# Selective scan: the next chunk's preparation, the copy of y and the sums put at later states

## What was changed

The lists of work are reordered; no instruction is added or removed. On TensorE the step product goes from the third to the fifth state (n == 4), the transposes of b and x to the thirteenth and fourteenth, those of y to the ninth and tenth; the new chunk's first sum moves from n == 3 to n == 4, and n == 5 makes two sums. On ScalarE both decays of a state come ahead of the scaled x; keeping the projection, the copy of y, the step's parts, its exponential and logarithm, and keeping b and the first half of x stand at n == 2, 4, 6, 8 and 12, the second half of x at 13. On GpSimd the step times u, and on VectorE the additions to y and the end of the step, move back by one or two states.

```diff
--- before.py
+++ after.py
@@ -578,24 +578,27 @@
                     drive(c, 0)
                     drive(c, 1)
                 for n in range(NS):
-                    if not c.first and n in (6, 7):
-                        turn_y(Before(c), n - 6)
+                    if not c.first and n in (8, 9):
+                        turn_y(Before(c), n - 8)
                     if nxt:
                         if n == 0:
                             project(nxt)
-                        if n == 2:
+                        if n == 4:
                             step_product(nxt, 0)
                             step_product(nxt, 1)
-                        if n == 9:
+                        if n == 12:
                             turn_b(nxt)
-                        if n in (10, 11):
-                            turn_x(nxt, n - 10)
+                            turn_x(nxt, 0)
+                        if n == 13:
+                            turn_x(nxt, 1)
                     of, at = following(c, nxt, n + 2)
                     if of:
                         drive(of, at)
-                    if n >= 3:
-                        sum_y(c, n - 3)
-                    elif not c.first:
+                    if n == 5:
+                        sum_y(c, 1)
+                    if n >= 4:
+                        sum_y(c, n - 3 if n > 4 else 0)
+                    if n < 3 and not c.first:
                         sum_y(Before(c), NS + n - 3)
                 if c.last:
                     sum_y(c, NS - 3)
@@ -672,7 +675,7 @@
                 act.copy(y_tok[:, :, :], p_y[:, :, :]).then_inc(s["y_kept"], 1)
 
             act.preload_act_table_set("natural_log_exp_and_others")
-            preparation = {1: keep_projection, 4: step_parts, 11: keep_b}
+            preparation = {2: keep_projection, 6: step_parts, 12: keep_b}
 
             def body(c, nxt):
                 if c.first:
@@ -692,21 +695,21 @@
                     of, at = following(c, nxt, n + 2)
                     if of:
                         decays(of, at, 0)
+                        decays(of, at, 1)
+                    if nxt and n == 13:
+                        keep_x(nxt, 1)
                     of, at = following(c, nxt, n + 3)
                     if of and at % 2 == 0:
                         times_b(of, at)
-                    of, at = following(c, nxt, n + 2)
-                    if of:
-                        decays(of, at, 1)
-                    if n == 2 and not c.first:
+                    if n == 4 and not c.first:
                         keep_y(Before(c))
                     if nxt and n in preparation:
                         preparation[n](nxt)
-                    if nxt and n == 6:
+                    if nxt and n == 8:
                         step_exp(nxt)
                         step_ln(nxt)
-                    if nxt and n in (10, 12):
-                        keep_x(nxt, n // 2 - 5)
+                    if nxt and n == 12:
+                        keep_x(nxt, 0)
                 if c.last:
                     keep_y(c)
 
@@ -736,7 +739,7 @@
                     step_times_u(c)
                 for n in range(NS):
                     times_c(c, n)
-                    if nxt and n == 8:
+                    if nxt and n == 9:
                         step_times_u(nxt)
 
             chunk_stream(pool, b, body)
@@ -785,9 +788,9 @@
                     begin_y(1)
                 for n in range(NS):
                     scan(c, n, 0)
-                    if n in (7, 9) and not c.first:
-                        add_y(Before(c), n // 2 - 3)
-                    if nxt and n == 8:
+                    if n in (9, 11) and not c.first:
+                        add_y(Before(c), n // 2 - 4)
+                    if nxt and n == 10:
                         finish_step(nxt)
                     scan(c, n, 1)
                 if c.last:
```

## What the kernel has to compute

```python
u_t  = scan-ordered convolution output, delta = softplus(dt_proj @ x_proj + bias)
def step(h, inp):
    ut, dt, bt, ct = inp
    dA = jnp.exp(dt[..., None] * A4)
    h = dA * h + (dt * ut)[..., None] * bt[:, :, None, :]
    y = jnp.einsum('bkdn,bkn->bkd', h, ct)
    return (h, y)
```

## Baseline

| | |
|---|---|
| median of 3 runs | 6469.61 us (6468.99 to 6470.73) |
| profiled execution | 6459.43 us, span 6457.4 us |
| busy: PE, DVE, ACT, POOL | 5707.8, 4501.1, 3163.5, 2772.3 us |
| scans (L764, DVE) | 1792 with a carry, 1260 ns each |
| products by c (L728, POOL) | 1024, 2376 ns each |
| decays (L658, ACT) | 2048, 717 ns each |

### One profiled run, no edit

The page is one execution under the profiler, slowest core; times in us unless marked ns, Lnnn a source line. Parts: engine busy times, 40 slices in busy tenths (PEclk is TensorE's granted clock), DMA queues, the critical chain, the costliest instruction groups (busy, mean ns, idle before and its releaser), DMA issues. The chain is left out here.

```text
span 6457.4 us, 129054 instructions
## 1 busy us (share of the span) xinstructions
PE 5707.8 (88%) x41691; PEld 5078.4 (79%) x41691; DVE 4501.1 (70%) x6434; ACT 3163.5 (49%) x5994; POOL 2772.3 (43%) x1648
## 2 busy tenths in 40 slices
PE   7799899999789999999996527999999989999998
PEld 5688888888668888888884325888888878888887
DVE  2798989889618989898995653556555565555664
ACT  2688888888638888888883211111111111111110
POOL 1699899999518999999992000000000000000000
PEclk8899999999889999999998868999999999999999
DMA  2455455555415555555552135777766676677775
GB/s 93 111 137 142 134 139 138 139 137 138 136 46 132 137 139 138 138 138 139 138 138 69 32 83 150 150 152 154 152 150 141 150 170 143 148 148 149 153 152 143
DMA packets 1098935, 858.20 MB, mean 133 GB/s; under 512 B 305622, under 2 KB 1021238, under 8 KB 1064374
## 3 DMA queue, kind: packets, MB, share of 16 engines
q1 hardware_dynamic: 1097974, 844.72, 54.1%
q10 hardware_dynamic: 720, 10.49, 0.4%
HBM read 811.50 MB, written 43.55 MB: 132 GB/s over the span
## 5 line engine op out<-in xcount | busy, mean ns | idle before, releaser
L728 POOL TENSOR_TENSOR read<-state,c_wide 128x1024 f32<-128x1024 f32 x1024 | 2419.3, 2376 | 293.4 <-DVE state L764 155.9
L764 DVE TENSOR_TENSOR_SCAN state<-decay,carry,p_drive 128x512 f32<-128x512 f32 x1792 | 2147.9, 1260 | 209.5 <-ACT decay L658 93.5
L1649 PE MATMUL p_y<-window,x_high 128*128 128x256 f32 x7936 | 1494.7, 286 | 0.0
L658 ACT ACTIVATE decay<-step,a_neg 128x512 f32<-128x512 f32 x2048 | 1401.7, 717 | 123.4 <-DVE state L764 114.5
L1713 ACT COPY term_blocks<-p_s 128x256 f32<-128x256 f32 x832 | 309.9, 372 | 2157.5 <-PE p_s L1649 2157.5
L1649 PEld LDWEIGHTS p_y<-window,x_high 128*128 128x128 f32 x7936 | 1242.6, 191 | 0.0
L1649 PE MATMUL p_y<-window,x_low 128*128 128x256 f32 x3968 | 1132.0, 285 | 0.0
L553 PE MATMUL p_y<-ident,read 128*128 128x128 f32 x8192 | 1061.4, 273 | 3.6 <-POOL read L728 3.6
L542 PE MATMUL p_drive<-diag_b,xu_tok 128*128 128x128 f32 x8192 | 1007.0, 276 | 2.3 <-DVE state L764 2.3
L542 PEld LDWEIGHTS p_drive<-diag_b,xu_tok 128*128 128x128 f32 x8192 | 962.5, 193 | 3.5 <-DVE state L764 2.7
L553 PEld LDWEIGHTS p_y<-ident,read 128*128 128x128 f32 x8192 | 929.2, 141 | 4.5 <-POOL read L728 4.5
(11 more groups left out here) (249 smaller groups left out, 5398.8 us busy)
## 6 DMA issues: line engine op xcount, KB each, us to landing
c_wide<-c_scratch SPq DMA_DIRECT2D x256, 1024.0 KB, 4.8
window<-taps_scratch SPq DMA_DIRECT2D x576, 257.0 KB, 6.4
diag_b<-diag_scratch SPq DMA_DIRECT2D x256, 512.0 KB, 4.1
window<-taps_scratch SPq DMA_DIRECT2D x768, 129.0 KB, 5.2
window<-taps_scratch SPq DMA_DIRECT2D x128, 513.0 KB, 7.4
window<-taps_scratch SPq DMA_DIRECT2D x64, 385.0 KB, 6.2
gate_scratch<-gate_out SPq DMA_DIRECT2D x16, 512.0 KB, 3.1
gate_in<-gate_scratch SPq DMA_DIRECT2D x8, 1024.0 KB, 6.4
```

What stands on the lines that cost most here:

```text
L658: act.activation(decay[:, n % 2, t, :], step[:, c.parity, t, :], ACT.Exp, scale=m.a_neg[:, DT2 * c.k + t, n:n + 1]).then_inc(s["decay"], 1)
L728: pool.tensor_tensor(read[:, n % 4, :, :], state[:, n % 4, :, :], wide, ALU.mult).then_inc(s["read_out"], 1)
L764: dve.tensor_tensor_scan(flip(state[:, n % 4, t, :], c), flip(decay[:, n % 2, t, :], c), flip(p_drive[:, n % 2, t, :], c), 0.0 if c.start ...
L1649: last = pe.matmul(out, x[:, source, blk, :], view[:, :, at:at + P][:, :, ::-1], start=first and x is m.x_high and z == 0, stop=True, skip ...
```

## Forecast, written ahead of the run

VectorE was taken as the bound, its work fixed and only its 4.5 us idle per chunk winnable; 2.0 us stay, so 2.5 us in 62 of 64 chunks, 155 us, gives 6315 us, range 6240 to 6430 us.

## On the chip

The kernel now needs 1.2% less time.

| | before | after |
|---|---|---|
| median | 6469.3 us (6465.98 to 6470.73, 4 runs) | 6391.6 us (6386.61 to 6400.95, 4 runs) |
| profiled span | 6457.4 us | 6398.9 us |
| chunk in row directions | 45.8 us (mean 46.0) | 43.7 us |
| chunk in column directions, from the third on | 46.6 us | 46.6 to 48.0 us (mean 47.1) |

The ratio after to before is 0.9882, 95% interval 0.9865 to 0.9899. The change wins 78 us, half of the 155 us of the forecast. In the later rounds of runs the kernel before took 6464.3 and 6463.8 us, so a difference between kernels of different rounds is uncertain by some 5 us.

The account below looks back on a forecast made before the run.

Parts of the forecast that it names:

- The stop at the copy: ScalarE, copying summed y at the third state: its 3.4 us stop per chunk vanishes two states later, with most decay waits.
- The step product: TensorE, moved to the fifth state: most of VectorE's 1.67 us wait per chunk for the next drive goes.
- What stays: VectorE: 2.0 of 4.5 us idle per chunk stay, as TensorE is crowded and step parts, exponential and logarithm push ScalarE behind.
- the way to the other side: GpSimd's fifth product awaits the held first sum; ring of four states starves, idle 5 us a chunk, 6500 us; slower 0.08.
- one gain for all 62 chunks: VectorE in the scan stage: 2.5 us won in each chunk with a chunk before, its work unchanged, 155 us.

## Afterwards

### Why the direction was right and the size twice too large

The prediction was a gain of 155 us, as 2.5 us in each of 62 chunks: of 4.5 us that VectorE idled per chunk, 2.0 us were to stay, and its work was to stay the same. Measured are 78 us. The main cause: in the column directions (k = 1 and 3, half of all chunks, where the addition to y goes to strided places) VectorE's work did not stay the same. Its step addition, which ends the next chunk's step by adding the logarithm, there met the start of a GpSimd product and took 3.4 us instead of 2.04 us, and these chunks won nothing; with the strided additions to y made contiguous, in both kernels, the same change is worth 132 us.

- **The stop at the copy.** The forecast was that ScalarE, which stood 3.4 us per chunk at the copy of the summed y, would no longer stop if the copy came two states later, and that VectorE's waits for decays would go with it. Right: both waits are gone from the trace. How much of the gain is due to it is less sure. In row directions, from 45.8 to 43.7 us a chunk, the copy and the new place of the sums alone, put into the kernel before, brought 1.0 us; all the rest of the change without them 0.7 us (45.1 us a chunk); together 2.1 us. But the step addition took another time in each of these kernels (1.72 us before, 1.41 us, 2.33 us, and 1.71 us after). If it counts one for one, as it did when it was moved alone, an estimate gives 0.7 to 0.8 us to the copy and the sums and 1.3 us to the rest, so that the stop is the smaller part.
- **The step product.** Its move was to take most of VectorE's wait for the next drive, 1.67 us in a column chunk and 1.5 us in a row chunk. Right in row chunks, where 0.41 us are left. In column chunks 0.5 us are left at this place, but a wait of 0.9 us for an earlier drive came in.
- **What stays.** 2.0 us of idle time were estimated to stay, mostly from ScalarE's step parts. In row chunks it is 2.7 us ((9.2 + 1.6)/4), 0.7 us too little forecast and wrong in kind: ScalarE causes none of it. VectorE waits 2.3 us a chunk for GpSimd, which waits 1.9 us for the held first sums. That this chain exists was named as the way to the other side, priced at 5 us; it was missed that it would act in part in any case, as a buffer of the state is free only after the carry copy that follows the next product. With three quarters of TensorE's step product left out of the changed kernel, GpSimd waited 0.9 us less for the sums, 0.3 us more for VectorE, and the chunk was 0.6 us shorter. In column chunks 3.0 us stay, 1.6 us for GpSimd and 1.5 us for drives.
- **The step that failed: one gain for all 62 chunks, with VectorE's work taken as fixed.** The 2.5 us were taken as the same in row and column directions. In row directions 2.1 us came. In column directions, at a full clock, VectorE's idle time fell by 1.2 us and its busy time rose by as much, 42.4 to 43.6 us; the chunk stayed at 46.6 us, and falls of the clock made the mean 47.1 us. This is why half of the expected gain is missing. There the addition to y is strided and takes 1.3 us instead of 0.65 us, in both kernels. In the new order the step addition of VectorE, which began 1.4 us into a GpSimd product before, comes to the very start of one. It waits for the whole product and takes 3.4 us, where it took 2.04 us before. TensorE runs dry for 2.6 us meanwhile, and in some chunks the granted clock falls to 0.50 for 5 us and a little more, so that these take 48.0 us; in the kernel before the granted clock was 1.00 throughout these chunks. The changed kernel with contiguous additions to y shows it best: 1.3 us less work a chunk made column chunks as short as row chunks, 43.7 us, and the kernel 6312.3 us. The kernel before, with the same edit, took 6444.6 us. Without this collision the change is worth 132 us, near to the forecast of 155 us; that is close to the 2.1 us of the row chunks in 62 chunks, 130 us.
- **That it is the collision and not the operands.** In the changed kernel with the step addition alone placed 1.2 us later, behind both scans of its state, it took 2.2 us in column chunks and 2.9 us in row chunks: it got shorter in one and longer in the other, and at a full clock the chunks followed, 46.6 to 45.5 us and 43.7 to 44.9 us. With GpSimd idle, in the first chunk of each batch, it takes 1.23 us. The Trainium skill, in "SBUF — State Buffer", section "Who interferes with whom", says that a VectorE instruction with two inputs in SBUF contends with a GpSimd instruction that reads SBUF, and that the order of issue decides who waits. The trace agrees, with 1.23 us alone and up to 3.4 us behind a product. The addition to y, which has one input in PSUM, keeps its 0.65 us beside GpSimd's products in row chunks.
- **The clock.** With the step addition moved, column chunks of 45.5 us (clock 1.00) mostly take turns with others of 46.9 us (clock 0.96), so one fall costs 1.4 us there. In the changed kernel column chunks with a mean clock of 0.96 are up to 0.5 us longer than those at 1.00, and those with 0.93 are 1.2 to 1.4 us longer. The fall shown came behind a stretch in which TensorE was busy 2.06 of 5 us. The Trainium skill, in "TensorE: Matmul & The Clock Gate", section "Why this matters for your kernels", advises against long idle gaps between bursts of matmuls, as the clock falls behind them. The windows agree in part: the clock was 0.50 behind the gap of 2.6 us in some chunks, and stayed at 1.00 behind the same gap in others.

What stays open: how the rest of GpSimd's wait for the first sums divides between the held copy and the two sums at one state, and why the clock falls in some column chunks and not in all.

### What to carry to other kernels

In a schedule in which four engines are each nearly full, read each kind of iteration by itself before a gain is multiplied by their number: here the same reordering brought 2.1 us in one kind and nothing in the other. When a wait is removed, add up busy time and waits on the next engine (41.8 + 1.9 us on GpSimd) to find what stops the gain. The VectorE addition that reads two SBUF operands had no fixed duration beside a busy GpSimd (1.4 to 3.4 us); look at where in the other's instruction such an instruction starts, and treat its place in the list as a parameter to be tried. When parts of a change are tried alone, compare this duration too, as the part may have moved it.

### What the runs showed of the hardware that was not expected

The 128x1024 addition with both inputs in SBUF took 1.23 us beside an idle GpSimd, and 1.4, 1.7, 2.0, 2.3, 2.9, 3.1 and 3.4 us depending on where in a 2.36 us GpSimd product it began: each time what was left of the product, plus 1.1 to 1.2 us. Between two products without a gap the addition got in and the next product took 1 us longer, in all row chunks of the changed kernel; in one chunk of the run with contiguous additions it waited for both, 4.06 us. Where GpSimd's next instruction was a 0.19 us carry copy, that one took 1.2 us. A stop of 2.6 us on TensorE was followed in some chunks by 5 us and a little more at a granted clock of 0.50, which cost a chunk about 1.4 us, and in others by no fall.
